# Turning on TensorE at the third attention's end, and a last layer norm tile by tile

## The diff under test

In the third attention the last two blocks are turned by TensorE into PSUM and copied by VectorE and ScalarE, in place of a DMA; the output's arrays and PSUM banks move. Key blocks 0 and 1 of the fourth attention, the mean sizes of the ternary weights and two of the six ternary passes go into the third attention's end. The two last value blocks go from the feed-forward into the fourth attention. The last residual addition, layer norm, turning and copy go tile by tile, tile 0 ahead of the final product. The rounding of the first two weight blocks of the last feed-forward goes into the fourth attention's loop.

```diff
@@ third attention
-                for n in range(N):
+                for n in range(N - 2):                       # turning DMAs
                     after(sp, pv, n - DEPTH + 1)
@@ vector
+                for half in range(HALVES):
+                    eng.wait_ge(vt_tn, FILLED + half + 1)
+                    eng.wait_ge(pv, N - 2 - DEPTH + 1)
+                    nc.vector.tensor_copy(last_copied(N - 2, half), banked(LAST_BANKS[half], F16)).then_inc(last_v, 1)
...
                 vs.mark(nc.vector.reciprocal(tot, tot))
+                eng.wait_ge(vt_tn, FILLED + 4)
+                nc.vector.tensor_copy(last_copied(N - 1, 1), banked(LAST_BANKS[3], F16)).then_inc(last_v, 1)
...
                 nc.vector.tensor_tensor(ao_, sums_, tot.unsqueeze(3).broadcast_to([P, T, H2, E2]), ALU.mult).then_inc(on, 1)
+                sizes_vector(vs, 0)
+                ternary(vs, 0, 0)
+                ternary(vs, 0, 1)
+                keys3_vector(vs, 0)
                 eng.wait_ge(pr, 1)
@@ gpsimd
+                keys3_gpsimd(gs, 0)
@@ scalar
-                eng.wait_ge(pv, N - 1)
-                scratch = nT[(N - 2) % DEPTH].rearrange("p c q -> p (c q)")
+                eng.wait_ge(nm[1], N - 1)
+                scratch = ex[:, (N - 2) % EXS, :]
                 sizes_scalar(0, scratch)
+                eng.wait_ge(vt_tn, FILLED + 3)
+                eng.wait_ge(pv, N - 1 - DEPTH + 1)
+                nc.scalar.activation(last_copied(N - 1, 0), banked(LAST_BANKS[2], F16), ACT.Copy).then_inc(vt_cp, 1)
+                sizes_scalar(1, scratch)
                 eng.wait_ge(atr, 1)
+                nc.scalar.activation(aT, ps[:, AOB, :].rearrange("p (k t) -> p k t", k=KB), ACT.Copy).then_inc(acp, 1)
+                keys3_scalar(ss, 0)
+                sizes_scalar(2, scratch)
@@ tensor
+                def last_turn(n, half):
+                    at = HALVES * (n - N + 2) + half
+                    bank = LAST_BANKS[at]
+                    if at == 0:
+                        eng.wait_ge(v3_cp, EARLY3 + len(LOOP3))
+                    after(eng, em, (0, HALVES * N - 2, HALVES * N - 1, HALVES * N - 2)[at])
+                    eng.wait_ge(nm[half], n + 1)
+                    for c in range(CTILES // 2):
+                        m = nc.tensor.transpose(banked(bank, F16)[:, c * P:(c + 1) * P],
+                                                n16[:, n % DEPTH, half * HALF + c * P:half * HALF + (c + 1) * P], ident_hf[:])
+                    m.then_inc(vt_tn, 1)
...
+                product(N - 4)
+                last_turn(N - 2, 0)
+                last_turn(N - 2, 1)
+                product(N - 3)
+                last_turn(N - 1, 0)
+                last_turn(N - 1, 1)
+                product(N - 2)
+                product(N - 1)
+                eng.wait_ge(em, HALVES * N)
+                keys3_part(0, 0)
                 eng.wait_ge(on, 1)
                 ...                                          # turn the output
+                sizes_tensor(0)
+                keys3_part(0, 1)
                 eng.wait_ge(acp, 1)
                 ...                                          # output weights
+                for kb in range(KB):
+                    keys3_part(1, kb)
+                sizes_tensor(1)
@@ its feed-forward, vector
-                ln_vector(vs, 5)
+                ln_vector(vs, 5, lambda vs: keys3_vector(vs, 1))
...
-                at = {0: [(sizes,), (ternary, 0, 0), (ternary, 0, 1)], 1: [(ternary, 0, 2), (ternary, 1, 0)], 2: [(ternary, 1, 1), (ternary, 1, 2)],
+                at = {1: [(scales,), (weights, 0, 2), (weights, 1, 0)], 2: [(weights, 1, 1), (weights, 1, 2)],
                       3: [(gate_value, 0)], ...
@@ keys of the fourth attention
+        def keys3_part(b, kb):
+            pe = nc.tensor
+            if kb == 0:
+                after(pe, k3_read, b - 1)
+            m = pe.matmul(ps[:, keys3_bank(b), :], ctxT[:, kb, columns3(b)], a3_wk[:, kb, :], start=kb == 0, stop=kb == KB - 1)
+            if kb == KB - 1:
+                m.then_inc(k3m, 1)
         def keys3_tensor(b):
...
-            m = project3(ps[:, keys3_bank(b), :], b, a3_wk)
-            m.then_inc(k3m, 1)
-            if b < len(LAST3):
-                values3_tensor(CTILES - len(LAST3) + b)
-            if b:
-                keys3_turn(b - 1)
+            if b > 1:
+                for kb in range(KB):
+                    keys3_part(b, kb)
+            keys3_turn(b - 1)
@@ fourth attention, vector
+                def tile_added(t):
+                    eng.wait_ge(rm, t + 1)
+                    vs.mark(nc.vector.tensor_tensor(x_res[:, t, :], x_res[:, t, :], ps[:, OUT, t * D:(t + 1) * D], ALU.add))
+                    vs.wait()
+                    tile_statistics(vs, t)
...
+                    if i == GROUPS + 1:
+                        tile_added(0)
...
-                eng.wait_ge(rm, T)
-                nc.vector.tensor_tensor(x_res[:], x_res[:], ps[:, OUT, :].rearrange("p (t c) -> p t c", t=T), ALU.add).then_inc(x_done, 1)
+                tile_xn(vs, 0)
+                ahead["m3_rest_of_first"](vs)
+                tile_added(1)
+                eng.sem_inc(x_done, 1)
+                tile_xn(vs, 1)
@@ scalar
+                values3_scalar(ss, CTILES - 2)
...
+                    if i == 2:
+                        values3_scalar(ss, CTILES - 1)
...
+                    if i in (GROUPS, GROUPS + 1):
+                        ahead["m3_round"](eng, i - GROUPS)
@@ tensor
+                eng.wait_ge(qc, QP - 2)
+                values3_tensor(CTILES - 2)
                 sums_of_squares(G - 1)
...
+                    if i == 1:
+                        values3_tensor(CTILES - 1)
...
+                tile_turned(eng, 0)
                 result(1)
@@ last feed-forward, gpsimd (the other feed-forwards keep their order)
-                    ln_gpsimd(gs, k)
+                    tile_rstd(gs, 0)
                     rest_w(eng, 0)
                     rest_w(eng, 1)
+                    rest_w2(eng, 0)
+                    rest_w(eng, 2)
+                    tile_rstd(gs, 1)
@@ scalar
-                    round_w(eng, 0)
-                    round_w(eng, 1)
-                    if down_parts:
-                        round_w2(eng, 0)
+                    tile_copied(eng, 0)
+                    nc.scalar.activation(of_tile(x_h, 0), of_tile(xnT, 0), ACT.Copy).then_inc(ln_ev, 1)
+                    round_w2(eng, 0)
                     round_w(eng, 2)
+                    tile_copied(eng, 1)
+                    nc.scalar.activation(of_tile(x_h, 1), of_tile(xnT, 1), ACT.Copy).then_inc(rounded, 1)
```

More of the change, by code:

```diff
@@ L564, in vector, with rest_of_first @@
                 nc.vector.tensor_tensor(x_res[:], x_res[:], ps[:, OUT, :].rearrange("p (t c) -> p t c", t=T), ALU.add).then_inc(x_done, 1)
+            def rest_of_first(vs):
+                vs.eng.wait_ge(ln_ev, ln_count(LAST_LN) + 1)
+                vs.mark(nc.vector.tensor_tensor(of_tile(x_l, 0), of_tile(xnT, 0), of_tile(x_h, 0), ALU.subtract))
+            ahead[name + "_rest_of_first"] = rest_of_first
             def gpsimd(gs):
@@ L631, in tensor @@
                     fill.tensor(0)
-                ln_tensor(eng, k)
-                eng.wait_ge(*small_in)
-                xnT_ready(eng, k)
+                    ln_tensor(eng, k)
+                    eng.wait_ge(*small_in)
+                    xnT_ready(eng, k)
+                else:
+                    eng.wait_ge(*small_in)
                 for j in range(T):
+                    if not fill:
+                        if j:
+                            tile_turned(eng, j)
+                        eng.wait_ge(ln_ev, ln_count(k) + 2 * j)
                     for kb in range(KB):
@@ L1400, in l2_attention @@
             nT = [take([CTILES, P], F16), take([CTILES, P], F16), far([CTILES, P], F16)]
-            ao, aT, o = take([T, D]), take([KB, TOK]), take([T, D])
+            take.at[0] = 23330
             less = take([P], F16)
@@ L1591, in product @@
                     m.then_inc(pv, 1)
-                for i in range(N + LAG):
-                    if i < N:
-                        scores(i, 0)
+                def last_turn(n, half):
[9 more added lines that the diff above has]
+                    m.then_inc(vt_tn, 1)
+                for i in range(N):
+                    scores(i, 0)
                     if 0 <= i - LAG:
                         product(i - LAG)
-                    if i < N:
-                        scores(i, 1)
+                    scores(i, 1)
                     for kb in range(KB):
@@ L1647, in sizes_scalar, with sizes_tensor, sizes_vector, ternary @@
                                  ).then_inc(f2_sums, 1)
+        def sizes_tensor(part):
+            nc.tensor.wait_ge(f2_sums, SIZES[part].stop)
+            after(nc.tensor, f2_sizes, 2 * part)
+            nc.tensor.matmul(ps[:, LN_BANK, SIZES[part]], ones[:], w_sum[:, SIZES[part]], start=True, stop=True).then_inc(f2_sizes, 1)
```

(61 more changed lines are left out.)

97 lines of the change are left out of this document (64 added, 33 removed).

## What the kernel has to compute

```python
x = x + _L2_xattn_ref(_layernorm(x, axis=-1), ctx_2048, ...)   # third attention
x = x + _L2_ffn_ref(_layernorm(x, axis=-1), ...)
x = x + _L3_xattn_ref(_layernorm(x, axis=-1), ctx_2048, ...)   # fourth attention
x = x + _L3_ffn_ref(_layernorm(x, axis=-1), ...)

# third attention, for each head
attn = jax.nn.softmax(jnp.einsum('bhqd,bhkd->bhqk', q, k), axis=-1)
attn = _fq_unsigned(attn, axis=-1)            # rounded to 255 levels
out = jnp.einsum('bhqk,bhkd->bhqd', attn, v).reshape(B, N, C) @ Wp + bp

# its feed-forward: every weight becomes -1, 0 or 1 times a mean size
gamma_w = jnp.clip(jnp.mean(jnp.abs(w)), 1e-05, None)
w_dq = jnp.clip(jnp.round(w / gamma_w), -1.0, 1.0) * gamma_w

# fourth attention
k = rms_norm((ctx @ Wk).reshape(B, S_enc, 4, 128), k_norm_w)
v = (ctx @ Wv).reshape(B, S_enc, 4, 128)

# last feed-forward
shared = _silu_and_mul(x @ shared_gate_up_w.T) @ shared_down_w.T * _sigmoid(x @ shared_gate_w.T)
combined = sum_e w_e * (_silu_and_mul(x @ w13[e].T) @ w2[e].T)
```

## Where the time went without the edit

| | |
|---|---|
| measured, median of 3 | 564.73 us (563.07 to 564.89) |
| the profiled execution | 560.62 us |
| its span, core 3 (the slowest) | 558.8 us; cores 552.8 to 558.8 us |
| mean granted TensorE clock, core 3 | 0.883 |
| busy over the span | TensorE 80%, VectorE 64%, ScalarE 48%, GpSimd 42% |

### One profiled run, no edit

How to read it: one execution, slowest core, us unless ns; L and a number is a source line. 1 busy time by engine, 2 the same in 40 slices (tenths; PEclk the granted TensorE clock), 3 DMA queues, 4 the chain that set the end, 5 groups by cost and what they waited for, 6 DMA issues and landing times.

```text
span 558.8 us, 8749 instructions; the slowest of 8 cores (552.8 to 558.8 us)
## 1 busy us (share of the span) xinstructions
PE 445.9 (80%) x3205; PEld 301.1 (54%) x3205; DVE 359.5 (64%) x743; ACT 270.6 (48%) x557; POOL 234.8 (42%) x288
## 2 busy tenths in 40 slices
PE   1997999978679895688788848677689699957996
PEld 0553788855434433144444434333359589846895
DVE  3345686767779994689888944687422354046776
ACT  2674364445310432789888964355452445123441
POOL 3555266323230000377777850855653200033782
PEclk9999899999778898588988677798999859976999
DMA  7972000039320007599999992500440004000000
GB/s 223 308 230 88 1 1 1 1 100 323 108 75 1 0 0 226 119 175 160 163 179 179 164 161 99 203 0 1 177 143 1 0 2 162 9 0 1 1 1 19
DMA packets 74705, 53.17 MB, mean 95 GB/s; under 512 B 69829, under 2 KB 70901, under 8 KB 72616
## 3 DMA queue, kind: packets, MB, share of 16 engines
q1 hardware_dynamic: 74664, 52.63, 39.1%
HBM read 35.58 MB, written 0.26 MB: 64 GB/s over the span
## 4 chain that ended last, share of the span: by engine, by line
PE 52%; DVE 20%; POOL 9%; issue 8%; ACT 5%; DMA 4%; SPq 1%; POOLq 0%; DVEq 0%; ACTq 0%
PE ps L380 11%; POOL arena_b L1440 4%; PE ps L1873 4%; DVE arena_a L1482 4%; PE ps L2140 3%; PE ps L1116 3%; PE ps L2147 3%; PE ps L2109 3%; DMA arena_c<-arena_b 2%; PE ps L1249 2%; PE ps L668 2%; PE ps L329 2%; PE ps L1318 2%; POOL arena_c L150 2%; PE ps L1578 1%
## 5 line engine op out<-in xcount | busy, mean ns | idle before, releaser
L1482 DVE TENSOR_SCALAR_CACHE_REDUCE arena_a<-ps,arena_c 128x1024 bf16<-128x1024 f32 x64 | 84.0, 1313 | 11.6 <-PE ps L1578 5.3
L1538 ACT ACTIVATE arena_a<-ps,arena_c 128x1024 f32<-128x1024 f32 x64 | 76.5, 1196 | 4.8 <-DVE arena_a L1482 4.8
L1578 PE MATMUL ps<-arena_c 128*128 128x512 bf16 x128 | 46.8, 460 | 15.8 <-ACT arena_a L1538 14.4
L148 POOL TENSOR_SCALAR var_e<-bn_mv 128x2 f32<-128x2 f32 x8 | 1.5, 191 | 134.2 <-DVE bn_mv L160 134.2
L1873 PE MATMUL ps<-arena_b,ctxT 128*128 128x512 f32 x104 | 52.3, 639 | 2.7 <-DVE x_res L1500 1.5
L380 PE MATMUL ps<-arena_c_r 128*128 128x256 f32 x306 | 46.8, 312 | 0.9 <-DVE arena_c_r L560 0.9
L380 PEld LDWEIGHTS ps<-arena_c_r 128*128 128x128 f32 x306 | 42.8, 215 | 3.3 <-DVE arena_c_r L560 1.1
L1440 POOL TENSOR_SCALAR arena_b<-arena_a,arena_c 128x1024 f16<-128x1024 f32 x32 | 35.8, 1119 | 3.4 <-DMA arena_c<-arena_b 0.3
L1440 POOL TENSOR_SCALAR arena_b<-arena_a 128x1024 f16<-128x1024 f32 x32 | 33.4, 1045 | 2.5
L1873 PEld LDWEIGHTS ps<-arena_b,ctxT 128*128 128x128 f32 x104 | 20.2, 207 | 21.9 <-issue 19.3
L1578 PEld LDWEIGHTS ps<-arena_c 128*128 128x128 bf16 x128 | 9.2, 104 | 41.3 <-ACT arena_a L1538 34.0
(11 more groups left out here) (321 smaller groups left out, 1066.4 us busy)
## 6 DMA issues: line engine op xcount, KB each, us to landing
arena_a<-in_m_wa SPq DMA_DIRECT2D x1, 2176.0 KB, 8.5
arena_a<-in_m_wb SPq DMA_DIRECT2D x1, 2176.0 KB, 14.5
arena_b<-in_m_w SPq DMA_DIRECT2D x1, 2176.0 KB, 10.1
ctxT<-in_ctxT SPq DMA_DIRECT2D x1, 2048.0 KB, 11.9
arena_a<-in_m_wa SPq DMA_DIRECT2D x1, 2048.0 KB, 14.7
arena_a<-in_m_wb SPq DMA_DIRECT2D x1, 2048.0 KB, 20.6
arena_a<-in_m_w SPq DMA_DIRECT2D x1, 2048.0 KB, 29.8
arena_a<-in_ctx SPq DMA_DIRECT2D x1, 2048.0 KB, 9.7
```

What stands on the lines that cost most here:

```text
L1482: nc.vector.tensor_scalar(scaled, score(i, half), nsq[:, j, h:h + 1], start, ALU.mult, ALU.min, accum_out=bias[:, i % 2, half:half + 1]).t ...
L1538: nc.scalar.activation(part(n, half, ex), score(n, half), ACT.Exp, scale=sq[:, j, h:h + 1], bias=bias[:, n % 2, half:half + 1], accum_out= ...
L1578: m = nc.tensor.matmul(score(n, half)[:, b * BANK:(b + 1) * BANK], a2_qT[:, h, j * P:(j + 1) * P], a2_kT[:, h // 2, (2 * half + b) * BANK: ...
```

## Timing with the edit

New time over old: 0.9857, so faster.

| | before | changed |
|---|---|---|
| measured with the prediction, median | 564.81 us (4 runs) | 555.81 us (4 runs, 555.52 to 557.35) |
| ratio | | 0.9857, 95% interval 0.9816 to 0.9898 |
| measured again later, median | 563.75 us (13 runs; 563.09 of the 11 that the ratio uses) | 553.68 us (6 runs; 550.78 of the 3), ratio 0.9779 (0.9695 to 0.9862) |
| the profiled execution, first measurement | 560.62 us | 555.82 us |
| span of the slowest core | 558.8 us | 554.0 us (core 1) |

A forecast was written before the change was run, and what follows sets the result against it. The prediction took three joints between layers, not throughput, to bound the kernel where the change acts. Its terms 1 + 5.5 + 3.5 - 1 = 9 us took 564.7 to 555.7 us, range 551 to 560.5.

The forecast's parts named there:

- three joints between layers: Third attention's end, the feed-forward behind it and the last norm: said to bound the kernel, gaining 1, 5.5 and 3.5 us.
- Third attention's end: TensorE's turning replaces the last DMA, some 2.5 us less until the last product; laid-in work gives part back; 1 us net.
- Feed-forward: Behind the third attention: gate and value product starts earlier, with key blocks, weight sizes and two passes already done; 5.5 us.
- What follows keeps its length: Behind the start of the feed-forward's gate and value product: the rest was to take as long as before.
- Last layer norm: Last residual write to gate logits, 7.7 us: tile 0 goes ahead inside the final product, about 4.3 us remain; 3.5 us gained.
- Give-back in the fourth attention: Two value projections inside the fourth attention, one in an idle gap, one under a wait, and some clock: 1 us lost together.

## Review

### Why the prediction was right

The forecast was 555.7 us, in a range of 551 to 560.5; measured were 555.8, and 553.7 at a repetition (550.8 in the three of its six executions that the ratio uses). The main cause is the one named: three joints between layers got shorter. In the median of the cores the third attention's end lost 2.5 us, its feed-forward 2.8 and the last layer norm 5.0, 10.3 us in all, and 0.7 us came back in the last feed-forward. With the last layer norm put back alone its stretch was 9.6 to 9.7 us again on all cores, against 4.7. With the key blocks, weight sizes and ternary passes (the laid-in work) put back in the feed-forward the kernel took 558.7 us against 553.7 (558.6 against 550.8 in the executions that the ratios use). With the DMA for the last two blocks put back, 15.7 and 14.4 us stood where 11.9 had been. That the sum met the measured time within 0.1 us is luck, as its terms were off in both directions:

- **Third attention's end: 1 us forecast, 2.5 measured (4.1 at the repetition).** The forecast had TensorE's turning save 2.5 us up to the last product, and the key products and ternary passes give 1.5 back behind it. The first half came true: from the start of the last exponential to the last product it took 8.2 us before, 5.8 and then 5.1 after. (The PSUM copies, put at about 1.2 us, took 0.69 us on VectorE and 1.01 on ScalarE.) The give-back didn't come: from the last product to the addition it took 7.4 us before and 6.4 and 6.3 after. On core 1 the addition does follow the two passes of 1.30 and 1.24 us and the key reduction with no gap. But with this work taken out of the third attention's end, in two runs, that part took 7.3 and 7.4 us again. The product with the output weights took 3.8 us in these runs and before, and 1.9 us where key products run just ahead of it: the granted clock is 0.50 (1.2 GHz) in the one case and on most cores 1.00 (2.4 GHz) in the other. So the laid-in work paid for itself here by the clock.
- **Feed-forward: 5.5 us forecast, 2.8 measured.** The gate product comes 4.4 us earlier (20.8 to 16.4 us after the residual addition), 1.1 less than forecast, and the stretch behind it grew by 1.6 us (34.2 to 35.8). "What follows keeps its length" is the sentence that failed. The product now starts at a low TensorE clock: its slowest matmul takes 634 ns, in place of 379, on all cores. On core 3 the product for the first tile takes 2.77 us on the chain instead of 1.74, 1.0 of the 1.6. TensorE had idled 4.00 us ahead of the turn before it, where it had idled 0.16. The turning on TensorE in the third attention isn't needed for this: with the DMA put back the same matmul took 634 ns too. Nor is it the earlier start alone: with the laid-in work put back the product started 22.6 us after the addition and five of eight cores still had a matmul of over 630 ns. With that work put back, the two stretches took 58.0 us against 52.3: 5.7 us, the size of the forecast. Against the kernel before it is only 2.8, since the kernel without the laid-in work runs the feed-forward 3.0 us slower than the kernel before. There the third key block took 3.3 to 3.8 us instead of mostly 1.9, behind an idle TensorE (4.62 us on core 0, before 1.62). Which part of the change opens that gap wasn't tried alone; the value blocks that had filled it are gone.
- **Last layer norm: 3.5 us forecast, 5.0 measured.** The mechanism was right: on core 3 the first gate matmul behind the addition came 7.7 us after its start before and 4.0 after, 3.7 less. The forecast stopped counting there. Of the eight gate matmuls (1.85 us) only the last four (1.02) are left behind the addition, the others go ahead of it, so up to the last logit the stretch went from 9.6 to 4.7 us in the median. The normalisation on this chain took 0.42 us for a tile, in place of 2.61 for two. The Trainium skill, in "SBUF — State Buffer", section "Who interferes with whom", says that a VectorE instruction in a two-port mode, which tensor_scalar can enter, and a GpSimd instruction block each other for whole instructions. The trace agrees: the 2.61 us lie beside two subtractions of 2.53 us together, and without one beside it the instruction takes 0.42.
- **Give-back in the fourth attention: 1 us forecast, none seen.** Queries 23.3 to 23.1 us. With the two value blocks put back in the feed-forward, both places kept their length (16.3 us to the gate product, 23.1 for the queries). 0.7 us appeared in the last feed-forward instead (53.7 to 54.3; 53.9 at the repetition).
- **Not forecast: the lengths of the fourth attention's loop.** It takes 47.7 us at full clock and about 52.5 with TensorE at 0.50 for some 13 us of it. Before, 5 of 8 cores had this dip; after the change 2 and then 1 of 8, with the values put back 3 of 8, with the laid-in work put back 2 and 3 of 8; with the norm put back 3 of 8 took 49.4 us or more. That the value products keep this long dip away isn't supported. What they do remove is another low stretch, at the loop's start: it was there on all 8 cores before and on all 8 with the values put back, and on none of the changed kernel's in two profiles (with the norm put back two cores had it, whose queries ran long as well, 29.3 and 30.6 us). It cost at most 0.4 us with the values put back. Whether any part of the change makes the long dip rarer stays open: one profile of the kernel before is too little to tell.
- **Why the median core gained 11.9 us and the measured time 9.0.** In the median of the cores the loop adds 4.9 us to the gain, and the fourth layer, which the change doesn't touch, takes 2.7 of it away. The measured time is that of the slowest core. In both profiles of the changed kernel that is a core that still had the long dip, so the loop gives nothing there; between the slowest cores of the two profiles before and after, the stretches from the last exponential to the last residual addition lost 10.7 us, and the part ahead of them, which the change hardly touches, took 4.9 us more. In the first of these profiles the fourth layer ended 2.5 to 7 us later on cores 0, 1, 6 and 7 than on the others. Stretches of the same length on all cores (the norm, the gate product) carry the gain; clock decides which core ends last.

### What to carry to other kernels

Price each joint between layers by its own chain, and look at the engine's clock in the stretch into which work is moved, not only in that where it stood. It went both ways here: the key products put ahead of the product with the output weights halved its time (3.8 to 1.9 us), and the gate product, 4.4 us earlier behind an idle TensorE, gave 1.6 us back. To undo a part of a change as a test, look first for handshakes that its new place needs, or the test adds a wait of its own (25.0 us against 22.6). On eight cores compare stretches by the median core, and the total by the slowest.

### What the runs showed of the hardware that wasn't expected

In the fourth layer, ahead of every changed line, the cores of one execution differ in granted clock, and four of them end it 2.5 to 7 us later than the other four. The stretch from 190 to 210 us in the changed kernel, core 1 and then core 3:

```profile
190.00:200.00 10.00, 9.12 (x15) 3.96 (x16) 9.93 (x48) 3.13 (x6) 0.00 (x0) 0.71 0.00 0
200.00:210.00 10.00, 8.94 (x20) 3.49 (x19) 5.69 (x15) 4.45 (x12) 0.00 (x0) 0.81 0.01 2
```

```profile
190.00:200.00 10.00, 9.17 (x23) 3.68 (x21) 9.86 (x45) 5.21 (x14) 0.00 (x0) 1.00 0.00 0
200.00:210.00 10.00, 8.18 (x20) 3.33 (x19) 9.12 (x14) 1.06 (x3) 0.00 (x0) 1.00 0.01 2
```
